# Three PSUM pairs for the score units and one pair for the side work in the second layer's attention

## The diff under test

The score units now go round three PSUM pairs (banks 0 to 5), and the fourth pair is for side work alone: bank 6 for the hidden layer, bank 7 for everything that ends in the output. Side matmuls are no longer turns of their own. Each of the four hidden chunks, each of the four expert output chunks, the spread and the attention's projection is issued behind a named unit of PE's order, and each ReLU behind a named unit of ACT's. The expert's output is computed a tile later, and the attention's projection is accumulated on top of it in bank 7, so DVE adds once a tile in place of three times. The minimum of the halves' maxima on DVE is gone; GpSimd forms the differences of the halves and clips them at zero in three small operations where it had one. The loop body now holds three tiles in place of one.

```diff
-NS, BUFS = 2, 4
-OTHERS = {14: "A", 20: "C", 26: "B", 32: "D"}
+NS, RING = 2, 3
 HALVES = [(h, s) for s in range(NS) for h in range(H1)]
 NC = len(HALVES)
-TURNS = list(HALVES)
-for _p in sorted(OTHERS):
-    TURNS.insert(_p, OTHERS[_p])
-AT = {v: k for k, v in OTHERS.items()}
 GROUP = (0, 64)
 
 EARLY = 16
-OPENING = {22: "A", 26: "B", 28: "C", 32: "D"}
-FIRST = list(HALVES)
-for _p in sorted(OPENING):
-    FIRST.insert(_p, OPENING[_p])
 EARLY_SLOT = [0, 1, 0, 1, 0, 1, 2, 0, 1, 2, 0, 1, 2, 0, 1, 2]
 KPART = (0, 1, 2, 0, 1, 0)
+
+SPREAD_AT, ATTN_AT = 9, 16
+OUT_AT = {12: 0, 13: 1, 14: 2, 15: 3}
+HIDDEN_AT = {17: 0, 21: 1, 25: 2, 29: 3}
+RELU_AT = {19: 0, 23: 1, 27: 2, 31: 3}
+FIRST_HIDDEN_AT = {20: 0, 23: 1, 26: 2, 29: 3}
+FIRST_RELU_AT = {22: 0, 25: 1, 28: 2, 31: 3}
+COMBINE_AT, WEIGH_AT, FINISH_AT = 3, 11, 18
...
+        def slot(t, n):
+
+            return (2 * (t + 1) + n) % RING
+
+        def units(eng, attend):
+
+            for t in range(4):
+                attend(t, t % RING)
+            with eng.Fori(0, T // 3 - 1) as i:
+                for j in range(3):
+                    attend(i * 3 + (4 + j), (4 + j) % RING)
+
+        def spread_bank(t):
+
+            return 0 if isinstance(t, int) and t == T - 1 else 7
...
-                n = t * 5
+                n = t * 7
 
                 pool.wait_ge(l_slots, (t + 1) * NC)
-                pool.wait_ge(mn_ready, t + 1)
-                pool.tensor_tensor(d, fT[:, 0, 0:H1].unsqueeze(2).broadcast_to([P, H1, NS]), m,
-                                   ALU.subtract).then_inc(comb, 1)
-
+                pool.sem_inc(tile_seen, 1)
+                pool.tensor_tensor(d[:, :, 0], m[:, :, 1], m[:, :, 0], ALU.subtract).then_inc(comb, 1)
+                pool.tensor_tensor(d[:, :, 1], m[:, :, 0], m[:, :, 1], ALU.subtract).then_inc(comb, 1)
+                pool.wait_ge(comb, n + 2)
+                pool.sem_inc(gaps_seen, 1)
+                pool.tensor_scalar(fT[:, 1, :], fT[:, 1, :], 0.0, None, ALU.min).then_inc(comb, 1)
...
-            def hidden(t, g):
-
-                act.wait_ge(h_done, t * 2 + g + 1)
+            def hidden(t, f):
+
+                act.wait_ge(h_done, t * FC + (f + 1))
                 if later(t):
-                    act.wait_ge(ffn_done, t * 2)
-                b = 2 * (AT["AB"[g]] % BUFS)
-                for n in range(2):
-                    f = 2 * g + n
-                    last = act.activation(hT[:, f, :], ps[:, b, n * P:(n + 1) * P], ACT.Relu, bias=c1T[:, f:f + 1])
-                last.then_inc(h_ready, 1)
-
-            def attend(t, turns, lagged):
-                for p, turn in turns:
-                    if isinstance(turn, tuple):
-                        exp_half(t, turn, 2 * (p % BUFS))
-                    if lagged and p == 3:
+                    act.wait_ge(ffn_done, t * FC + (f + 1 - FC))
+                act.activation(hT[:, f, :], ps[:, 6, f * P:(f + 1) * P], ACT.Relu,
+                               bias=c1T[:, f:f + 1]).then_inc(h_ready, 1)
+
+            def attend(t, phase):
+                first = isinstance(t, int) and t == 0
+                relu_at = FIRST_RELU_AT if first else RELU_AT
+                for n in range(EARLY if first else 0, NC):
+                    exp_half(t, HALVES[n], 2 * slot(phase, n))
+                    if not first and n == COMBINE_AT:
                         combine_exp(t - 1)
-                    if turn in ("A", "B"):
-                        hidden(t, "AB".index(turn))
-
-            attend(0, list(enumerate(FIRST))[EARLY:], False)
-            with act.Fori(1, T) as t:
-                attend(t, list(enumerate(TURNS)), True)
+                    if n in relu_at:
+                        hidden(t, relu_at[n])
+
+            units(act, attend)
...
-            def row_maxima(t):
-
-                dve.wait_ge(l_max, (t + 1) * NC)
-                if later(t):
-                    dve.wait_ge(comb, t * 5)
-                dve.tensor_reduce(fT[:, 0, 0:H1], lnm[:, bass.ds(t, 1), :].rearrange("p a (h s) -> p (a h) s", s=NS),
-                                  AX.X, ALU.min).then_inc(mn_ready, 1)
-
             def weigh(t):
 
                 dve.wait_ge(f_done, t + 1)
                 if later(t):
                     dve.wait_ge(o_done, t)
-                dve.tensor_tensor(optT[:], vT[:, tok(t)], ps[:, 2 * (AT["A"] % BUFS) + 1, 0:P], ALU.mult
+                dve.tensor_tensor(optT[:], vT[:, tok(t)], ps[:, spread_bank(t), P:2 * P], ALU.mult
                                   ).then_inc(opt_ready, 1)
 
             def finish(t):
 
                 dve.wait_ge(o_done, t + 1)
-                dve.wait_ge(ffn_added, (t + 1) * 2)
-                xv = x1[:, bass.ds(t, 1), :].rearrange("p a c -> p (a c)")
-                dve.tensor_tensor(xv, xv, ps[:, 2 * (AT["B"] % BUFS) + 1, 0:C], ALU.add).then_inc(o_ready, 1)
-
-            def add_ffn(t, g):
-                dve.wait_ge(ffn_done, t * 2 + g + 1)
-                if g:
-                    dve.wait_ge(ffn_added, t * 2 + 1)
-                elif not later(t):
+                if isinstance(t, int) and t == 0:
                     dve.wait_ge(biased, 2)
                 xv = x1[:, bass.ds(t, 1), :].rearrange("p a c -> p (a c)")
-                dve.tensor_tensor(xv, xv, ps[:, 2 * (AT["CD"[g]] % BUFS), 0:C], ALU.add).then_inc(ffn_added, 1)
-
-            def maxima(t, turns, lagged):
-                for p, turn in turns:
-                    if isinstance(turn, tuple):
-                        max_half(t, turn, 2 * (p % BUFS))
-                    if lagged and p == 1:
-                        row_maxima(t - 1)
-                    if lagged and turn == "A":
+                dve.tensor_tensor(xv, xv, ps[:, 7, 0:C], ALU.add).then_inc(o_ready, 1)
+
+            def attend(t, phase):
+                first = isinstance(t, int) and t == 0
+                for n in range(EARLY if first else 0, NC):
+                    max_half(t, HALVES[n], 2 * slot(phase, n))
+                    if not first and n == WEIGH_AT:
                         weigh(t - 1)
-                    if lagged and turn == "B":
+                    if not first and n == FINISH_AT:
                         finish(t - 1)
-                    if turn in ("C", "D"):
-                        add_ffn(t, "CD".index(turn))
-
-            maxima(0, list(enumerate(FIRST))[EARLY:], False)
-            with dve.Fori(1, T) as t:
-                maxima(t, list(enumerate(TURNS)), True)
-            row_maxima(T - 1)
-            dve.wait_ge(comb, (T - 1) * 5 + 3)
+
+            units(dve, attend)
...
-            def replicate(t):
-
-
-                pe.wait_ge(comb, t * 5 + 5)
-                pe.transpose(ps[:, 2 * (AT["A"] % BUFS) + 1, 0:P], frep[:], ident[:]).then_inc(f_done, 1)
+            def spread(t):
+
+
+                pe.wait_ge(comb, t * 7 + 7)
+                if later(t):
+                    pe.wait_ge(o_ready, t)
+                pe.transpose(ps[:, spread_bank(t), P:2 * P], frep[:], ident[:]).then_inc(f_done, 1)
 
             def attn_out(t):
 
                 pe.wait_ge(opt_ready, t + 1)
-                pe.matmul(ps[:, 2 * (AT["B"] % BUFS) + 1, 0:C], optT[:], w_outT[:], start=True, stop=True
-                          ).then_inc(o_done, 1)
-
-            def hidden(t, g):
-
-                for n in range(2):
-                    f = 2 * g + n
-                    last = pe.matmul(ps[:, 2 * (AT["AB"[g]] % BUFS), n * P:(n + 1) * P], w1e[:, f:FF:FC],
-                                     xn1T[:, tok(t)], start=True, stop=True)
-                last.then_inc(h_done, 1)
-
-            def expert_out(t, g):
-
-                pe.wait_ge(h_ready, t * 2 + g + 1)
-                for n in range(2):
-                    f = 2 * g + n
-                    last = pe.matmul(ps[:, 2 * (AT["CD"[g]] % BUFS), 0:C], hT[:, f, :], w2e[:, f, :],
-                                     start=(n == 0), stop=(n == 1))
-                last.then_inc(ffn_done, 1)
-
-            def wait_free(p, t, turns, lagged):
-
-                q, s, lg = p - BUFS, t, lagged
-                if turns is FIRST and q < EARLY:
-                    if p % BUFS < 3:
-                        last = max(m for m in range(EARLY) if EARLY_SLOT[m] == p % BUFS)
-                        pe.wait_ge(l_slots, last + 1)
-                    else:
-
-                        pe.wait_ge(gate_step, 2)
-                        pe.wait_ge(rem_ready, T)
-                    return
-                if q < 0:
-                    q, s, lg = q + len(TURNS), t - 1, True
-                user = turns[q]
-                if isinstance(user, tuple):
-                    pe.wait_ge(l_slots, s * NC + (HALVES.index(user) + 1))
-                elif user in "CD":
-                    pe.wait_ge(ffn_added, s * 2 + (1 + "CD".index(user)))
+                pe.matmul(ps[:, 7, 0:C], optT[:], w_outT[:], start=False, stop=True).then_inc(o_done, 1)
+
+            def hidden(t, f):
+
+                if later(t) or f:
```

(152 more changed lines are left out.)

## What the kernel has to compute

```python
# second layer, x is (1, 2048, 128)
xn = _layernorm(x, axis=-1)
q, k, v = split((xn @ w_in.T + b_in).reshape(b, l, 16, -1), 3)   # width 8 a head
att = einsum('blhd,bmhd->blmh', q, k) * scale
att = softmax(att, axis=2)
opt = einsum('blmh,blhd->blhd', att, v)          # v of the query's own token
attention = opt @ w_out.T + b_out
top1 = argmax(mean(xn) @ Wr + br)                # one expert
h = relu(xn @ W1[top1] + b1[top1])               # 128 -> 512
ffn = h @ W2[top1] + b2[top1]                    # 512 -> 128
x = x + attention + ffn
```

## Baseline

| what | value |
|---|---|
| profiled execution | 862.87 us |
| its span in the profile | 861.1 us |
| busy share of the span: PE, DVE, ACT, POOL | 71%, 93%, 91%, 22% |
| row maximum of a unit (L875, DVE), 512 of them | 1212 ns each |
| exponential of a unit (L586, ACT), 512 of them | 1091 ns each |
| read of its accumulator (L586, ACT) | 200 ns each |
| score matmul of a unit (L1246, PE), two a unit | 602 ns each, overlapped |
| granted PE clock from 307 us on (five stretches of 37 us) | 0.50 |
| DVE busy in each of those stretches | 36.81 of 37.00 us |
| ACT busy in each of those stretches | 36.78 of 37.00 us |
| L1010 (`weigh`): instruction ahead of it in the loop, first and last of 15 | 306.4 and 830.6 us |
| exponential of the halves' weights (L670, ACT), one of them | starts at 522.38 us |
| ReLU of one hidden chunk (L680, ACT) | 362 ns each |
| sum with an expert half (L1027, DVE), two a tile | 276 ns each |
| minimum over the halves' maxima (L1002, DVE), one a tile | 172 ns each |

### Profiler output for the unedited kernel

The page is one execution under the profiler, slowest core; times in us unless marked ns, Lnnn a source line. Parts: engine busy times, 40 slices in busy tenths (PEclk is TensorE's granted clock), DMA queues, the critical chain, the costliest instruction groups (busy, mean ns, idle before and its releaser), DMA issues.

```text
span 861.1 us, 14087 instructions
## 1 busy us (share of the span) xinstructions
PE 613.0 (71%) x3259; PEld 313.0 (36%) x3259; DVE 797.9 (93%) x1553; ACT 782.1 (91%) x1848; POOL 191.8 (22%) x249
## 2 busy tenths in 40 slices
PE   5789999999975665756666676666767666675764
PEld 4668887887851221212212121121212112121211
DVE  6788888888879999999999999999999999999996
ACT  3687887787778999999999999999999999999997
POOL 4734544544532101010110101011010101101010
PEclk9999999999995555555555555555555555555555
DMA  6000111111122000000000000000000000000000
GB/s 178 2 1 21 25 32 37 24 30 37 26 53 60 19 10 12 12 9 21 0 21 12 9 17 5 21 0 21 12 9 21 0 21 0 21 12 9 21 0 6
DMA packets 61633, 18.28 MB, mean 21 GB/s; under 512 B 54696, under 2 KB 61229, under 8 KB 61485
## 3 DMA queue, kind: packets, MB, share of 16 engines
q1 hardware_dynamic: 61612, 18.05, 8.7%
HBM read 10.70 MB, written 4.19 MB: 17 GB/s over the span
## 4 chain that ended last, share of the span: by engine, by line
ACT 48%; issue 29%; PE 10%; DVE 9%; SPq 1%; ACTq 1%; DMA 1%; POOL 0%; DVEq 0%; POOLq 0%
ACT ps L586 34%; ACT sp L567 9%; DVE lnm L875 4%; PE ps L1224 2%; PE ps L1195 2%; PE ps L1207 2%; ACT xkT L680 2%; PE ps L1246 1%; ACT pTs L488 1%; DVE yTs L737 1%; PE ps L1176 1%; PE ps L1240 1%; ACT vs L488 1%; DVE st L709 1%; ACT parts L488 1%
## 5 line engine op out<-in xcount | busy, mean ns | idle before, releaser
L875 DVE TENSOR_REDUCE lnm<-ps 128x1024 f32 (+1 forms) x512 | 586.5, 1212 | 3.9 <-PE ps L1246 3.8
L586 ACT ACTIVATE ps<-ps,lnm 128x1024 f32<-128x1024 f32 x512 | 557.6, 1091 | 7.2 <-DVE lnm L875 3.8
L1246 PE MATMUL ps<-kst,xnT 48*128 48x512 bf16 x1024 | 302.3, 602 | 177.3 <-ACT ps L586 171.3
L1246 PEld LDWEIGHTS ps<-kst,xnT 48*128 48x128 bf16 x1024 | 52.1, 101 | 408.1 <-ACT ps L586 378.8
L457 POOL TENSOR_TENSOR fT<-fT,lnm 128x32 f32<-128x32 f32 x16 | 3.9, 246 | 465.8 <-ACT ps L586 465.8
L586 ACT ACTIVATION_READ_ACCUMULATOR ps<-ps,lnm (+1 forms) x512 | 102.2, 200 | 0.0
L567 ACT ACTIVATE sp<-sp,z 128x128 f32<-128x128 f32 x256 | 98.7, 393 | 0.1
L423 POOL TENSOR_TENSOR sp<-sp,z 128x512 f32<-128x512 f32 x64 | 65.3, 1042 | 108.4 <-DVE z L863 108.4
L833 DVE CUSTOM_DVE_ANT_0 sp<-ps,biasm 128x128 f32<-128x128 f32 x240 | 53.1, 286 | 3.4 <-issue 1.5
L1359 PE MATMUL ps<-xkT 128*128 128x128 f32 x128 | 39.1, 461 | 15.4 <-ACT ps L586 15.4
L567 ACT ACTIVATION_READ_ACCUMULATOR sp<-sp,z 128x1 f32 x256 | 49.5, 193 | 0.0
(11 more groups left out here) (163 smaller groups left out, 648.7 us busy)
## 6 DMA issues: line engine op xcount, KB each, us to landing
xnT<-scr_q SPq DMA_DIRECT2D x64, 96.0 KB, 2.4
kst<-parts SPq DMA_DIRECT2D x96, 32.0 KB
scr_q<-parts SPq DMA_DIRECT2D x16, 96.0 KB, 2.0
xs<-in_L_attn_x SPq DMA_DIRECT2D x4, 256.0 KB, 3.2
biasm<-in_alibi SPq DMA_DIRECT2D x1, 1024.0 KB, 5.1
scr_q<-parts SPq DMA_DIRECT2D x16, 64.0 KB, 1.8
out<-x SPq DMA_DIRECT2D x16, 64.0 KB, 1.6
pTs<-in_L_attn_wq SPq DMA_DIRECT2D x4, 128.0 KB
```

What stands on the lines that cost most here:

```text
L586: act.activation(bank(b, 2), bank(b, 2), ACT.Exp, bias=col(lnm), accum_out=col(lz)).then_inc(l_slots, 1)
L875: dve.tensor_reduce(lnm[:, bass.ds(t, 1), i:i + 1].rearrange("p a b -> p (a b)"), bank(b, 2), AX.X, ALU.max, negate=True).then_inc(l_max, 1)
L1246: last = pe.matmul(ps[:, b + n, :], qst[r:r + ROWS, h, :], kst[r:r + ROWS, c, h, :], start=True, stop=True)
```

## Measured

Run time went up by 7.4%.

The changed kernel takes 926.17 us (median of 5 runs, 926.01 to 927.71), the kernel before took 862.78 us in the same comparison. The ratio is 1.074, with a 95% interval of 1.0725 to 1.0755: 63.4 us slower. Its profiled execution took 927.71 us, with a span of 925.9 us.

A forecast was written before the change was run, and what follows sets the result against it. DVE was taken to bound the second layer: 36.2 + 2.8 + 0.6 + 0.5 + 0.65 + 0.5 = 41.25 us a tile, 57 us more in 15 tiles, about 5 in tile 0. Predicted 925 us, range 900 to 941.

The forecast's parts named there:

- That DVE bounds the stage, at 1.13 us a unit and 36.2 us a tile: Second layer: row maxima on DVE set the pace, 1.13 us each, so 32 take 36.2 of the tile's 37.44 us.
- the product and the one sum: On DVE in each second-layer tile: the product and the one remaining sum were to cost 0.5 us.
- The gain of some 8 us: Two expert sums and one small minimum leave DVE: about 0.55 us a tile, 8 us in 15 tiles, if nothing else stopped it.
- That three pairs leave no slack, so that every delay of PE or ACT reaches DVE: Second-layer ring: a pair's trip takes 3.4 us for three units of 1.13 us, so any PE or ACT delay stops DVE.
- That each of the chunks 1 to 3 brings the next unit 0.95 us late: PE stands through a ReLU (0.36 us) and the hidden chunk (0.65 us); three such delays make 2.8 us a tile.
- In tile 0: First tile of the second layer: chunks wait for a ReLU one unit further on, costing about 5 us.
- That the first output chunk waits 0.6 us for the product on DVE: On PE, the first expert output chunk waits for the product issued behind unit 11 on DVE: 0.6 us a tile.
- That the spread costs 0.5 us, and the projection, the other output chunks and the last ReLU 0.65 us: Per tile: the spread waits for GpSimd, 0.5 us; the projection, other output chunks and last ReLU add 0.65 us.
- That the tile times fifteen and tile 0 are the whole sum: Whole kernel: 3.8 us more a tile, 57 us in 15 tiles, and about 5 us in tile 0 make 925 us.
- The forecast of 62 us: Whole kernel's forecast slowdown: 57 us in 15 tiles and about 5 us in tile 0, leading to 925 us.
- The strongest way to the other side: PE runs further ahead of ACT, waits end unseen, DVE keeps its 0.55 us a tile: 855 us; faster given 0.04.

## Afterwards

### Why the prediction was right, and what it left out

The change made the kernel 63.4 us slower, and the main cause is a wait on PE. A hidden chunk is one of the four matmuls of the expert's hidden layer in a tile (L1345). Hidden chunks 1, 2 and 3 stand behind score units on PE whose turn comes before ACT has read out the chunk before with its ReLU. PE stood 46.1 us in 48 such waits, and everything behind it in its order stood too. With this wait taken away by a second bank, and nothing moved, the kernel took 886.8 us in place of 926.17; with the chunks moved one unit later instead, 886.28 us. About 39 us are shown to be this wait's. The next two shares are the wait of the first output chunk for the product on DVE (13.3 us less with it and what follows one unit later) and the three jumps back of the new loop (5.1 us); the rest is side work that shows in a ring of three pairs. The shares overlap, and no run has all the edits together.

- **That DVE bounds the stage, at 1.13 us a unit and 36.2 us a tile.** It held: the sum from DVE's starts closes with these numbers, and the product and the one sum cost 0.4 us where 0.5 was forecast. The gain of some 8 us from the two expert sums and the small minimum was swallowed. No run with the expert's work in it came below the kernel before; only with that work left out did it take 858.97 us, 3.6 us less, with 4.9 us of jumps back in it.
- **That three pairs leave no slack, so that every delay of PE or ACT reaches DVE.** It held for waits, and for other work only in part. The ring alone is not the loss: without the expert's side work DVE kept a step of 1.14 us on three pairs. With that work in it, and no wait on the last ReLU, a tile was 38.87 us against 36.99 without: 1.9 us for eight chunks, each of which takes PE 0.65 us more (1.26 us for a unit with one behind it, 0.61 without), and four ReLUs. PE's usual gap between two units is 0.5 us, and a chunk that waits for nothing can run in it; that this is why so little shows was not tested.
- **That each of the chunks 1 to 3 brings the next unit 0.95 us late.** The starts on DVE give 0.99 us, with ACT's ReLU, then PE's chunk, then PE's unit as the links of the chain. In tile 0, where each chunk was forecast to wait for a ReLU one unit further on, DVE stood 1.83, 1.84 and 1.84 us. The last 16 units of tile 0 and the first two of tile 1 took 26.2 us by DVE's starts and 21.9 before, 4.2 us more; 5 were forecast.
- **That the first output chunk waits 0.6 us for the product on DVE.** 0.55 us were measured. With the output chunks, the projection, hidden chunk 0 and the final sum one unit later, the kernel took 873.47 us in place of 886.8 us.
- **That the spread costs 0.5 us, and the projection, the other output chunks and the last ReLU 0.65 us.** The first was too large and the second too small: spread, combination and last ReLU together cost 0.5 us, the output chunks and the projection 0.7. PE needed 1.26 us for a unit with an fp32 chunk behind it, as the starts of two neighbouring output chunks (599.63 and 600.89 us) show, and that is more than DVE's 1.13. The two errors cancel, and the tile came out as 41.30 us where 41.25 was forecast.
- **That the tile times fifteen and tile 0 are the whole sum.** This step failed. It left out the loop body of three tiles. At each of the three jumps back ACT started its next exponential 1.5 to 1.8 us late, 5.1 us in all, and PE and DVE waited for it; in the kernel before, a loop of that form cost 8.6 us with nothing else of the change (871.11 against 862.50 us), and there it was DVE that stopped. It also left out that tiles 1 to 3 are now written out, and took 40.3 us and not 41.3. With both, 4.2 us in tile 0, 3 tiles of 2.9, 12 of 3.85 and 5.1 for the jumps are 64 us, against 63.4 measured. The forecast of 62 us came near it partly because these two omissions have opposite signs.

The strongest way to the other side, that PE runs far enough ahead for its waits to end unseen, could not happen with this ring: PE may start unit 22 only when ACT has ended unit 19, and the ReLU stands behind that same unit 19. PE did reach chunks 1, 2 and 3 before the ReLU had ended in every tile; the 48 waits (three in each of 16 tiles) are all that there could be.

The Trainium skill, in "Runtime: NRT & Kernel Launch", section "Instruction fetch mechanics", says that a taken branch whose target is outside the small window of instructions that the engine holds "forces a DMA fetch of the target page before execution can continue". The traces agree: between 345 and 850 us the loop of one tile moved nothing on an instruction queue, the loop of three moved 19 packets on one and 4 on another, and ACT stood 1.61 us behind the first jump back, with the maximum that it needed already there.

### What to carry to other kernels

In a ring of n buffers the producer issues unit u when the consumer has ended unit u - n. So work in the producer's order that waits for the consumer's side work behind unit v must stand behind unit v + n at the earliest, or the producer stands through it; here that one place, off by one unit, cost 40 us (926.17 against 886.28). Before pairs are taken from a ring, add up one trip of a pair (3.4 us here, an estimate from the rows of the kernel before) and compare it with n times the step of the bounding engine (3 x 1.13 us). When the two are equal, a wait on side work comes out in full (0.99 us forward to DVE for each of three here), and side work that waits for nothing still comes out in part (1.9 us a tile here). And unrolling a loop body to make buffer numbers constant has its own price, to be looked for behind the jump back, on each engine: the profile named another engine for the stop, whose result had been there for over 2 us.

### What the runs showed of the hardware

- A loop body of three tiles of 32 units made one engine stop behind each jump back, and not the same one in both kernels. In the changed kernel it was ACT, 1.5 to 1.8 us a pass; in the kernel before with that loop it was DVE, in two stops of 2.3 and 1.4 us at the first jump, 3.3 to 3.7 us a pass. PE, which jumps back too, never stopped for itself. Two packets moved on an instruction queue around each jump in the first kernel and five in the second. Why it is one engine in one kernel and another in the other was not tested.
- The jump back of a loop of one tile cost nothing that shows: its tiles take 37.44 us, and tiles of the long loop with no jump ahead of them 37.45 to 37.49 us.
- DVE's stop behind a hidden chunk that waits for the last ReLU is 0.90 us in the loop and 0.70 us where the tiles are written out and every wait is on a constant. With all tiles written out twelve tiles got 1.0 us shorter each, 12 us of the 926. In the kernel before it was worth little: 37.17 against 37.45 us a tile.
